# Weight splits moved earlier in a four-cycle attention and mixture-of-experts kernel, with longer stretches of filler matmuls

### What does this kernel compute?

```python
def reference(x, ...):              # x: 32 x 64 x 256, f32
    # 0: adapter
    hidden = gelu(x @ down_W.T + down_b)                       # 256 -> 64
    hidden = expert_W[domain] @ hidden + expert_b + domain_emb
    x = layernorm(hidden @ up_W.T + up_b + x) * gamma + beta
    # 1: attention, 16 heads of 16, over 64 tokens
    x = layernorm(x) * (1 + scale) + shift
    p = softmax(where(mask, -inf, q @ k.T / 4 + attention_bias))
    x = x + (p @ v) @ Wo + bo
    x = x + gelu2(layernorm(x) * g2 + beta2 @ W1 + b1) @ W2 + b2   # 256 -> 1024 -> 256
    # 2: rotation of pairs of elements by theta and phi
    # 3: mixture of experts
    h = style(layernorm(x), per-sequence statistics over tokens)
    gates, idx = top_k(softmax(h @ router_w), 2)
    y = sum over the two of gate * (relu(h @ exp_w1[e] + exp_b1[e]) @ exp_w2[e] + exp_b2[e])
    return x + y
```

### What does the change do?

Four things move. On ScalarE, `split_high` of parts 0, 1 and 2 of the next chunk stand earlier in the cycle: part 0 before the first `exponentials`, part 1 between the two, part 2 before `token_gates`. On VectorE, `split_low` of part 0 stands before the second `scores`, part 1 right behind `norm3`, and `rotate` runs before the second `sums`. On TensorE, the filler between the two context stages grows from 10, 6 and 10 matmuls in the three cycles to 20, 15 and 18. On GpSimd, `select` no longer waits for `h0_ready`.

```diff
@@ -629,7 +629,6 @@
                 rotate_odd(c)
                 probabilities(c + 1, 1)
                 if c + 3 < NCH:
-                    pool.wait_ge(h0_ready.sem, h0_ready.of(c, 2))
                     select(c + 3)
                 if c + 2 < NCH:
                     add_bias(c + 2)
@@ -852,8 +851,9 @@
                     feed_forward(c, range(5, KF))
                 else:
                     feed_forward(c, range(KF))
+                split_high(c + 1, 0)
                 exponentials(c + 1, 0)
-                split_high(c + 1, 0)
+                split_high(c + 1, 1)
                 exponentials(c + 1, 1)
                 if c + 2 < NCH:
                     queries(c + 2)
@@ -861,17 +861,16 @@
                 context(c + 1, 0)
                 norm3(c)
                 context(c + 1, 1)
-                split_high(c + 1, 1)
                 if c + 2 < NCH:
                     mask(c + 2, 0)
                 take_x2(c + 1)
                 if c + 2 < NCH:
                     mask(c + 2, 1)
+                split_high(c + 1, 2)
                 token_gates(c)
                 rows(c)
                 if c + 3 < NCH:
                     hidden(c + 3)
-                split_high(c + 1, 2)
                 if c + 2 < NCH:
                     keep(c + 2)
                     values(c + 2)
@@ -1400,18 +1399,18 @@
                 if c + 2 < NCH:
                     scale_norm, *_ = attention(c + 2)
                     scale_norm()
+                split_low(c + 1, 0)
                 scores(1)
                 sums(0)
                 for g in range(2):
                     second_residual(g)
+                rotate()
                 sums(1)
-                rotate()
                 norm3()
-                split_low(c + 1, 0)
+                split_low(c + 1, 1)
                 style_stats()
                 style_scale()
                 style_apply()
-                split_low(c + 1, 1)
                 stages = second_half(c + 1)
                 norm2, *_ = stages
                 choose()
@@ -1896,7 +1895,7 @@
                 if c > 0:
                     keep_clock(4, (7, 15)[c - 1])
                 context(c + 1, 0)
-                keep_clock(4, (10, 6, 10)[c])
+                keep_clock(4, (20, 15, 18)[c])
                 turn3(c)
                 if c + 2 < NCH:
                     pe.wait_ge(k_ready.sem, k_ready.of(c + 2, 2))
```

### Where does the old version spend its time?

One profiled execution on the slowest core, in us unless ns is written; L12 is line 12 of the kernel. 1 busy time (PEld: TensorE's weight loads), 2 busy tenths in 40 slices (PEclk: granted clock), 3 DMA queues, 4 the chain that ended last, 5 costly groups with the idle time before them and its releaser, 6 DMA issues.

```text
span 668.4 us, 15662 instructions
## 1 busy us (share of the span) xinstructions
PE 585.1 (88%) x4981; PEld 420.4 (63%) x4982; DVE 445.3 (67%) x1284; ACT 307.4 (46%) x643; POOL 219.9 (33%) x137
## 2 busy tenths in 40 slices
PE   3979989999879998689977998898799999999992
PEld 1537565386754867537764477676577778777771
DVE  6756994868889789815897628666444656464651
ACT  2329357434565444654342415564464434444440
POOL 3141614039144380342801502124411322231322
PEclk9978899899987999779977999899899999999997
DMA  6994019500396303873037966845322222122220
GB/s 200 310 246 163 4 51 233 189 8 1 126 236 238 127 0 128 223 249 127 1 126 281 355 249 245 269 133 137 97 41 42 48 33 46 35 42 39 51 36 0
DMA packets 41177, 86.37 MB, mean 129 GB/s; under 512 B 7321, under 2 KB 31938, under 8 KB 37026
## 3 DMA queue, kind: packets, MB, share of 16 engines
q1 hardware_dynamic: 21248, 56.47, 24.5%
q0 software_dynamic: 8352, 16.99, 13.5%
q10 hardware_dynamic: 11522, 12.20, 6.2%
HBM read 57.10 MB, written 29.44 MB: 129 GB/s over the span
## 4 chain that ended last, share of the span: by engine, by line
PE 53%; DVE 15%; ACT 9%; DMA 8%; issue 6%; POOL 3%; ACTq 2%; SPq 1%; another core or an unknown queue 1%; DVEq 0%; POOLq 0%
PE bank L1753 9%; PE bank L1944 8%; DMA stage<-in_moe_w 6%; PE bank L1762 5%; PE bank L1933 5%; PE bank L1935 4%; PE bank L1934 4%; PE bank L1945 4%; PE bank L1652 3%; DVE w_moe L1131 2%; ACTq L881 2%; DVE sc_sum L1138 2%; ACT w_moe L710 2%; PE bank L1689 2%; POOL w_moe L557 2%
## 5 line engine op out<-in xcount | busy, mean ns | idle before, releaser
L1933 PE MATMUL bank<-xs_f,w_moe 128*128 128x128 f16 x624 | 124.0, 222 | 10.5 <-issue 5.9
L893 ACT ACTIVATE stage<-bank,cols 128x128 f32<-128x128 f32 x312 | 88.5, 375 | 82.4 <-PE bank L1935 40.5
L1934 PE MATMUL bank<-xs_f,w_moe 128*128 128x128 f16 x624 | 123.6, 221 | 1.6 <-issue 1.6
L1935 PE MATMUL bank<-xs_f,w_moe 128*128 128x128 f16 x624 | 124.1, 222 | 1.0 <-issue 1.0
L646 POOL DMA_INDIRECT out_x<-x_kept,ids x39 | 62.8, 1610 | 175.3 <-DVE x_kept L1519 125.6
L1933 PEld LDWEIGHTS bank<-xs_f,w_moe 128*128 x624 | 61.6, 99 | 49.3 <-issue 21.4
L1944 PE MATMUL bank<-w_moe,split 128*128 x208 | 80.5, 389 | 0.4
L1753 PE MATMUL bank<-w_moe 128*128 128x512 f32 x128 | 62.8, 653 | 6.9 <-ACT w_moe L755 6.8
L1934 PEld LDWEIGHTS bank<-xs_f,w_moe 128*128 x624 | 61.8, 99 | 4.3 <-issue 1.2
L1935 PEld LDWEIGHTS bank<-xs_f,w_moe 128*128 x624 | 61.5, 99 | 3.1 <-issue 2.3
L557 POOL TENSOR_TENSOR w_moe<-w_moe,sc_max 128x2048 f32<-128x2048 f32 x8 | 29.0, 3620 | 103.0 <-DVE sc_max L1133 103.0
(11 more groups left out here) (274 smaller groups left out, 1195.5 us busy)
## 6 DMA issues: line engine op xcount, KB each, us to landing
stage<-in_moe_w SPq DMA_DIRECT2D x16, 1024.0 KB
w_split<-split SPq DMA_DIRECT2D x16, 1024.0 KB, 5.0
w_moe<-w_split SPq DMA_DIRECT2D x8, 2048.0 KB
w_moe<-in_bias POOLq DMA_DIRECT2D x8, 1024.0 KB
xs<-dispatched ACTq DMA_DIRECT2D x41, 130.0 KB
w_moe<-in_x_f SPq DMA_DIRECT2D x4, 512.0 KB, 7.5
w_moe<-in_x_t SPq DMA_DIRECT2D x4, 512.0 KB, 12.3
out_x<-x4b ACTq DMA_DIRECT2D x4, 512.0 KB
```

The source lines that it names most:

```text
L893: ins = act.activation(h32[j][:, f, :], bank[banks + g][:, P * (f % 4):P * (f % 4) + P], ACT.Relu, bias=moe_b1[:, bass.ds(e, 1), f], scale ...
L1933: pe.matmul(o, hi, xs_f[j][:, k, :], start=(k == 0), stop=False)
L1934: pe.matmul(o, hi, xs_f[j][:, KD + k, :], start=False, stop=False)
L1935: mm = pe.matmul(o, lo, xs_f[j][:, k, :], start=False, stop=(k == KD - 1))
```

### How fast was the old version?

| what | before |
| --- | --- |
| median of three executions | 667.84 us |
| the profiled execution's own time | 670.39 us |
| its span on the core | 668.4 us |
| TensorE (PE) busy | 585.1 us, 88% |
| VectorE (DVE) busy | 445.3 us, 67% |
| ScalarE (ACT) busy | 307.4 us, 46% |
| GpSimd (POOL) busy | 219.9 us, 33% |
| idle time of ACT before `split_high`, waiting for the load of `stage` | 20.8 us in 8 waits |
| chain that ended last, share of PE | 53% |
| chain that ended last, share of the load of `stage` | 6% |

### Did it help?

New time over old: 1.0068, so slower.

The changed kernel takes 672.04 us (median of 8 runs, 670.46 to 674.32); the kernel before, timed beside it, 667.59 us (8 runs, 663.84 to 670.39). The ratio is 1.0068, with a 95% interval of 1.0039 to 1.0098: slower by about 4.5 us.

The account below looks back on a forecast made before the run. The prediction took TensorE and the in-order lists of ScalarE and VectorE to end almost together. Cycle 1 about 0, cycle 2 about +2 to +3, cycle 3 about -2 gave no net change, 668.5 us, range 660.5 to 675.5.

Parts of the forecast that it names:

- No net change, 668.5 us: Whole kernel: cycle 1 about 0, cycle 2 about +2 to +3, cycle 3 about -2 us, so 668.5 us.
- Cycle 2 costs 2 to 3 us net: Cycle 2: longer fillers and late loads of parts 0 and 1, less the earlier splits' win, about +2 to +3 us.
- The hold itself: Cycle 2: part 0's load makes the second scores slip 2 us; part 1's holds the second exponentials back about 4 us.
- The win behind `turn3`: Before the next feed-forward: splitting earlier removes ScalarE's waits, winning some 2 to 3 us in each of the first two cycles.
- Cycle 1 costs nothing: Cycle 1 as a whole: its net change was put at about 0 us.
- Fillers cost TensorE about 2 us in cycles 1 and 2: Between the two context stages: ten and nine more filler matmuls cost about 2.3 and 2.1 us, delaying `turn3`.
- The rival case: After the first context: TensorE waits anyway, fillers are free, removed waits pay 3 us per cycle: 659 us; faster, chance 0.38.
- The removed waits of ScalarE win 2 to 3 us in each of the first two cycles: Before the feed-forward: ScalarE's idles of 3.05 and 5.04 us for `stage` in cycle 1 go; some 2 to 3 us won.
- Cycle 3 gives 2 us back: Cycle 3: eight more fillers fit into a gap before `turn3`; a warmer clock may return 2 us or so.

### Why was the prediction right in its range and wrong in its sum?

**The main cause.** The kernel became 0.7% slower because, in cycle 2, VectorE and ScalarE held the second half of the attention back for weight parts that had not landed yet: the second scores on VectorE waited for the load and both splits of part 0, and the second exponentials on ScalarE for the load and `split_high` of part 1, both of which the change had put ahead of them. VectorE took up the second scores 31.22 us after the start of the feed-forward. With `split_low` of part 0 put behind them and `split_high` of part 1 out from between the exponentials, in cycle 2 alone, it did so after 26.57 us, cycle 2 shrank from 89.50 to 85.05 us, and the kernel took 669.63 us against 669.57 for the one before (ratio 0.9999, 0.9979 to 1.0019).

How the loss divides between the two parts stays open, as they were not timed apart in cycle 2. In the trace of the changed kernel part 0 held the second scores for the longer time, from about 228 to 234.0 us; the exponentials, whose input was ready at 238.87 + 3.62 = 242.5 us, began at 243.91, held for 1.4 us by part 1. But with part 1 alone moved, in all cycles, cycle 2 already fell to 86.60 us. That kernel as a whole took 672.49 us (ratio 1.0050, 1.0032 to 1.0068), no gain that can be shown, with a new wait of 2.89 us in cycle 1.

**"No net change, 668.5 us."** The measured 672.04 us lies in the range of 660.5 to 675.5, but the likeliest case was wrong: the time rose by 4.5 us.

**Cycle 2 costs 2 to 3 us net.** This term failed. In the traces cycle 2 went from 83.79 to 89.50 us, 5.7 us more. The hold itself was foreseen, and nearly to size: the second scores were to slip by 2 us and slipped by 2.6 (231.41 to 234.00), part 1 was to land near 242 us and its split began at 242.09, and the second exponentials were to come about 4 us later and came 3.96 (239.95 to 243.91). Three other things were off.

- The terms do not add up to what was said. A hold of 4 us and fillers of 2.1, less a win of 2 to 3, make 3.1 to 4.1 us and not 2 to 3.
- What the idle of TensorE does to its clock was put at nothing. Behind the idle of 4.45 us the granted clock was 0.50 instead of 1.00, and TensorE took 9.24 us instead of 6.99 from the seven fillers to the next ones, 2.25 us more. With the parts moved back in cycle 2 the idle was gone and the same stretch took 6.99 us again.
- The win behind `turn3` was 0.99 us.

The 5.71 us are then 2.51 up to the seven fillers, 2.25 of clock, 1.94 of longer fillers, less 0.99. The prediction also dated everything from the old trace. The feed-forward ahead had run partly at the lower clock level there (its 32 matmuls took 16.16 us, against 13.90 after), so in the new kernel TensorE had the scores ready sooner, at about 228 us, while the load of part 0 came no sooner (issued at 221.92 us, 221.10 before). VectorE idled 3.53 us, and `split_low` took 3.12 us instead of 2.3, beside a GpSimd operation. The time that the faster feed-forward won was lost in the hold.

**Cycle 1 costs nothing.** It took 84.61 us instead of 85.12, but by luck: the feed-forward at its start, ahead of every moved stage, took 14.00 us in the one trace and 15.70 in the other. With it alike the cycle costs 1.2 us more.

**Fillers cost TensorE about 2 us in cycles 1 and 2.** Wrong for the new order. `norm3` on VectorE comes so late in cycle 1 that `turn3` waits 1.45 us for it behind all twenty fillers. With the fillers at their old number the changed kernel took 677.97 us, ratio 1.0144 (1.0118 to 1.0170), slower than with the long ones. In cycle 1 a wait of 3.60 us ahead of `turn3` then left TensorE at a granted clock of 0.70 behind it instead of 1.00; where the rest of the time went the traces do not show. The rival case, that TensorE waits there anyway and the fillers are free, had this part right; what it lacked was the hold in cycle 2.

**The removed waits of ScalarE win 2 to 3 us in each of the first two cycles.** Right in cycle 1, where `turn3` to the next feed-forward fell by 2.58 us in these two traces. In cycle 2 it was 0.99 us, in cycle 3 it was 1.60 us.

**Cycle 3 gives 2 us back.** It gave 2.04 us (84.50 to 82.46), but not as told: `turn3` still took 1.97 us, at the lower clock level. The clock gave its part back at the feed-forward, which took 14.00 us instead of 16.93.

**Not foreseen: `select` without its wait.** The removed wait had kept `select` behind `norm3`. Without it, `select` ran beside VectorE's four-element operations, three of which took 0.96 to 1.12 us instead of 0.16 or 0.17. With the wait back the changed kernel took 671.24 us against 669.57 (ratio 1.0022, 1.0002 to 1.0041), and `turn3` came 51.63 us after the feed-forward instead of 53.24. So `select` has a share of the loss; its size stays open, since the interval just meets that of the changed kernel (1.0039 to 1.0098).

### What carries over to other kernels?

Before work that waits for a transfer is put ahead of other work on an in-order engine, set the landing time of that transfer against the time at which the other work's input will be ready in the new kernel, cycle by cycle. Here the same move was harmless in cycle 1, where the load was issued 1.2 us after the start of the feed-forward and TensorE took 33.37 us from the end of the feed-forward to the fillers in both traces. In cycle 2, where the load was issued 19.1 us after that start, it held the second scores back by about 5.5 us. An idle time of TensorE costs more than its length: 2.25 us more here, for the matmuls behind it. A wait that looks idle on an engine with slack can be what keeps it away from another engine, and filler matmuls are judged in the order in which they run: the longer ones made the old order slower by 1.7%, while in the new one taking them out cost about 0.8%.

### What did the runs show of the hardware?

In the stretches read here, VectorE operations with two tensors in SBUF that began behind a GpSimd tensor operation ended only after it. The exceptions began within 0.03 us of it: `rotate`'s first multiplication in the kernel before, at 158.91 us beside a GpSimd operation from 158.88 us and again at 244.48 beside one from 244.45, kept its 0.63 us. In cycle 2 of the changed kernel `rotate`'s first multiplication began at 242.54 us and took 4.08 us instead of 0.63, beside a GpSimd operation from 242.44 to 246.06. In cycle 1 operations on four elements went from 0.16 or 0.17 to between 0.96 and 1.12 us, among them one with a single tensor input (TENSOR_SCALAR on int32, 0.96). A reduction, with one input, kept its 2.28 us beside the same kind of GpSimd operation (148.56 and 148.73 us). This agrees with the Trainium skill, page "SBUF — State Buffer", section "SBUF: two separate sides", by which the port pair that VectorE and GpSimd share is "an exclusive lock, not a bandwidth split".

The load of one 1 MB part took 6.98 to 10.53 us where the chains of waits of before and after show it, but 15.74 and 17.26 us in cycles 1 and 2 of the kernel before with only the longer fillers, which moved it against the bias loads and the dispatch. In cycle 1 it was issued 1.84 us later than in the kernel before (186.96 against 185.12 us) and landed 7.05 us later. One trace shows it.

After an idle of 4.45 us, with no matmul between 244.0 and 248.4 us, TensorE's granted clock was 0.50 for the next 3 us. In the kernel before, without the idle, it was 1.00 in the same stage.
